# Attention outputs through DRAM to the projection, and a later place for the routing of the first three batch rows

### What does this kernel compute?

```python
# x: (4, 1024, 128); 16 heads of 8; 8 experts, hidden size 352
x = x + attn(layernorm(x))     # softmax(q k^T / sqrt(8)) v, heads side by side, @ w_o.T
n = layernorm(x).reshape(4096, 128)
scores = n @ router            # (4096, 8)
vals, idx = top_k(scores, 1)
gated = sigmoid(vals) * n      # to the chosen expert only
routed = (silu(gated @ w1[idx]) * (gated @ w3[idx])) @ w2[idx]
shared = (silu(n @ ws1) * (n @ ws3)) @ ws2
out = x + shared + routed
```

### What does the change do?

The accumulator's rows go from o_rows to DRAM by DMA and come back as attnT (heads x 8 on the partitions, tokens along the free axis), undivided. The denominators come back spread over 128 partitions; VectorE takes one reciprocal per batch row; the results go to DRAM and return, each head's row copied to its 8 partitions; GpSimd multiplies. Both transposes and the division per half are gone. The projection of both last chunks stands in the feed-forward stage. The statistics of a chunk are spread over three steps. The routing of rows 0 to 2 moves to steps 236 to 240, all 24 scatters follow at step 240, and 24 instead of 14 shared tiles stand before the first routed ones.

```diff
+INVERT_AT = {(b + 1) * NG * STEPS + 5: b for b in range(B - 1)}
+HEADS_AT = {(b + 1) * NG * STEPS + 8: b for b in range(B - 1)}
+PROJECT_AT = {(c // 2 + 1) * NG * STEPS + (10, 13)[c % 2]: c for c in range(EARLY)}
+TURN2_AT = {(c // 2 + 1) * NG * STEPS + (18, 22)[c % 2]: c for c in range(EARLY)}
+ROUTE_AT = {(c // 2 + 1) * NG * STEPS + (21, 25)[c % 2]: c for c in range(EARLY)}
+CHOOSE_AT = (ALL_UNITS - UNITS - 2 * LEAD) // 2 + 1
-PLACE_AT = COUNT_AT + 3
+PLACE_AT = COUNT_AT + 2
-TABLE_AT = ALL_STEPS - 14
-SCATTER_FIRST = 10
-S_FIRST, S_MIDDLE = 14, 10
+TABLE_AT = PLACE_AT + 1
+S_FIRST, S_MIDDLE = 24, 0
-LAST_NORM, LAST_TURN, LAST_PROJECT = 1, 2, 3
-TURN2 = {4: NCH - 2, 8: NCH - 1}
-ROUTE = {5: NCH - 2, 9: NCH - 1}
-CHOOSE_LAST, GATE_LAST, COUNT_LAST, PLACE_LAST, TABLE_LAST = 10, 11, 12, 13, 15
+INVERT_LAST = 5
+PROJECT = {9: NCH - 2, 10: NCH - 1}
+TURN2 = {13: NCH - 2, 16: NCH - 1}
+ROUTE = {14: NCH - 2, 17: NCH - 1}
+CHOOSE_LAST, GATE_LAST, COUNT_LAST, PLACE_LAST, TABLE_LAST = 18, 19, 20, 21, 22
...
+            def move_half(half):
+                b, at = divmod(half, 2 * NG)
+                g, q = divmod(at, 2)
+                sp.wait_ge(acc_copied, half + 1)
+                for j in range(HG):
+                    sp.dma_start(o_nums[b, q, g * HG + j, :, :], o_rows[32 * j:32 * j + DH, q, :]).then_inc(o_out[q], 16)
+                sp.dma_start(o_dens[b, q, g * HG:(g + 1) * HG, :], o_rows[DH:P:32, q, :]).then_inc(o_out[q], 16)
+            def gather_heads(b):
+                for q in range(2):
+                    sp.wait_ge(o_out[q], 16 * (HG + 1) * NG * (b + 1))
+                if b > 0:
+                    sp.wait_ge(proj_psum, 2 * b)
+                    sp.wait_ge(rden_ready, b)
+                sp.dma_start(den[:], o_dens[b].rearrange("q h (s e) -> (h s) q e", s=DH)).then_inc(den_in, 16)
+                sp.dma_start(attnT[:], o_nums[b].rearrange("q h d t -> (h d) q t")).then_inc(heads_in, 16)
+                sp.wait_ge(rden_ready, b + 1)
+                sp.dma_start(o_invs[b].rearrange("q h (s e) -> (h s) q e", s=DH), rden[:]).then_inc(rden_out, 16)
+                sp.wait_ge(rden_out, 16 * (b + 1))
+                if b > 0:
+                    sp.wait_ge(aT_ready, 2 * b)
+                for d in range(DH):
+                    sp.dma_start(inv[d:P:DH, :, :], o_invs[b].rearrange("q h t -> h q t")).then_inc(inv_in, 16)
...
+                    at = 2 * (b * NG + g)        # SyncE, behind load_group of each group
+                    if at > 0:
+                        move_half(at - 1)
+                        if g == 0:
+                            gather_heads(b - 1)
+                    move_half(at)
...
+            def scale_heads(c):                  # GpSimd, at HEADS_AT
+                b, q = divmod(c, 2)
+                pool.wait_ge(heads_in, 16 * (b + 1))
+                pool.wait_ge(inv_in, 16 * DH * (b + 1))
+                pool.tensor_tensor(attnT[:, q, :], attnT[:, q, :], inv[:, q, :], ALU.mult).then_inc(aT_ready, 1)
...
-            def out_transpose(half):             # TensorE, once per half
-                bank = ring_bank("turned", half, 0)
-                bank_free(pe, "turned", half, 0)
-                pe.wait_ge(acc_copied, half + 1)
-                for i in range(4):
-                    mm = pe.transpose(ps[:, bank, i * P:(i + 1) * P], o_rows[:, half % 2, i * P:(i + 1) * P],
-                                      ident[:])
-                mm.then_inc(o_psum, 1)
-            def norm(half):                      # VectorE, once per half
-                dve.wait_ge(o_psum, half + 1)
-                dve.reciprocal(rden[:], src[:, :, :, DH]).then_inc(rden_ready, 1)
-                dve.wait_ge(rden_ready, half + 1)
-                dve.tensor_tensor(dst.rearrange("p t (h d) -> p t h d", d=DH), src[:, :, :, 0:DH],
-                                  rden[:].rearrange("p t (h o) -> p t h o", o=1).broadcast_to([P, 4, HG, DH]),
-                                  ALU.mult).then_inc(norm_done, 1)
+            def invert(b):                       # VectorE, at INVERT_AT
+                dve.wait_ge(den_in, 16 * (b + 1))
+                if b > 0:
+                    dve.wait_ge(rden_out, 16 * b)
+                dve.reciprocal(rden[:], den[:]).then_inc(rden_ready, 1)
...
-                    for v in (w, w + 1):         # VectorE, each step
-                        if v < ALL_UNITS:
-                            row_max(0, v)
+                    if w < ALL_UNITS:
+                        row_max(0, w)
+                    if n - 1 in PROJECT_AT:
+                        row_stats(PROJECT_AT[n - 1], 0, CT // 2)
+                    if n - 2 in PROJECT_AT:
+                        row_means(PROJECT_AT[n - 2])
+                    if w < ALL_UNITS:
+                        row_max(0, w + 1)
```

More of the change, by code:

```diff
@@ L93, in preln_attention_moe_kernel @@
     k_parts = nc.dram_tensor("k_parts", (H, 3 * DH, B * S), BF16, kind="Internal").ap()
+    o_nums = nc.dram_tensor("o_nums", (B, 2, H, DH, CH), F32, kind="Internal").ap()
+    o_dens = nc.dram_tensor("o_dens", (B, 2, H, CH), F32, kind="Internal").ap()
+    o_invs = nc.dram_tensor("o_invs", (B, 2, H, CH), F32, kind="Internal").ap()
     x_sorted = nc.dram_tensor("x_sorted", (NT * P, D), F32, kind="Internal").ap()
@@ L136, in preln_attention_moe_kernel @@
         ident_b = sb("ident_b", [P, P], BF16)
-        rden = sb("rden", [P, 4, HG], F32)
+        den = sb("den", [P, 2, CH // DH], F32)
+        rden = sb("rden", [P, 2, CH // DH], F32)
+        inv = sb("inv", [P, 2, CH], F32)
         attnT = sb("attnT", [P, 2, CH], F32)
@@ L195, in preln_attention_moe_kernel @@
                 ring += [("scores", n + 1, p) for p in range(HG)]
-            if n % TB == 1 and n > 1:
-                ring.append(("turned", n // TB - 1, 0))
             if n % STEPS == STEPS - 4 and n // STEPS + 1 < GROUPS:
                 ring.append(("maxima", n // STEPS + 1, 0))
-            if n in TURN_AT:
-                ring.append(("attnT", TURN_AT[n], 0))
             if n in PROJECT_AT:
@@ L209, in preln_attention_moe_kernel @@
                 ring.append(("counts", 0, 0))
-        ring.append(("turned", HALVES - 1, 0))
         ring_place = {use: i for i, use in enumerate(ring)}
@@ L257, in preln_attention_moe_kernel @@
         acc_copied = sem("acc_copied")
-        o_psum = sem("o_psum")
+        o_out = [sem(f"o_out{i}") for i in range(2)]
+        heads_in = sem("heads_in")
+        den_in = sem("den_in")
         rden_ready = sem("rden_ready")
-        norm_done = sem("norm_done")
-        aT_psum = sem("aT_psum")
+        rden_out = sem("rden_out")
+        inv_in = sem("inv_in")
         aT_ready = sem("aT_ready")
@@ L290, in preln_attention_moe_kernel @@
         gated_pool = sem("gated_pool")
-        scattered = sem("scattered")
+        scattered = [sem(f"scattered{i}") for i in range(2)]
         xs_loaded = [sem(f"xs_loaded{i}") for i in range(2)]
@@ L352, in bank_free @@
                     eng.wait_ge(exp_done, n * HG + p + 1)
-                elif kind == "turned":
-                    eng.wait_ge(norm_done, n + 1)
                 elif kind == "maxima":
                     eng.wait_ge(max_kept, n + 1)
-                elif kind == "attnT":
-                    eng.wait_ge(aT_ready, n + 1)
                 elif kind == "x2":
@@ L466, in _ @@
             batch_row(B - 1, True)
+            move_half(HALVES - 1)
+            gather_heads(B - 1)
             def load_sorted(j):
@@ L479, in _ @@
             sp.wait_ge(pv_done, ALL_STEPS)
-            for first, n, tiles in zip(FIRST_SLOT, SLOTS, PHASES):
-                sp.wait_ge(scattered, 16 * tiles.stop)
+            for arrived, first, n, tiles in zip(scattered, FIRST_SLOT, SLOTS, PHASES):
+                sp.wait_ge(arrived, 16 * len(tiles))
                 for j in range(first, first + n):
                     load_sorted(j)
-                    if j - LAG >= first:
+                    if j >= LAG:
                         store_y(j - LAG)
-                for j in range(first + n - LAG, first + n):
-                    store_y(j)
+            for j in range(NT - LAG, NT):
+                store_y(j)
             for k, tiles in enumerate(FINAL_PARTS):
@@ L596, in gate_rows @@
                 pool.wait_ge(x2n_ready, stop // CT)
-                pool.wait_ge(aT_psum, stop // CT)
                 tiles = slice(first, stop)
@@ L603, in scatter @@
                 pool.indirect_dma_start(out=x_sorted, out_offset=bass.IndirectOffsetOnAxis(ap=row[:, t:t + 1], axis=0),
-                                        in_=gated[:, t, :], in_offset=None).then_inc(scattered, 16)
+                                        in_=gated[:, t, :], in_offset=None).then_inc(scattered[t // n_early], 16)
             for n in range(ALL_STEPS):
@@ L613, in _ @@
                     split_max(g + 1)
+                if n in HEADS_AT:
+                    for q in range(2):
```

(74 more changed lines are left out.)

### Where does the old version spend its time?

The page is one execution under the profiler, slowest core; times in us unless marked ns, Lnnn a source line. Parts: engine busy times, 40 slices in busy tenths (PEclk is TensorE's granted clock), DMA queues, the critical chain, the costliest instruction groups (busy, mean ns, idle before and its releaser), DMA issues.

```text
span 923.2 us, 20314 instructions
## 1 busy us (share of the span) xinstructions
PE 859.7 (93%) x7866; PEld 354.2 (38%) x7866; DVE 732.9 (79%) x989; ACT 686.7 (74%) x1346; POOL 172.0 (19%) x352
## 2 busy tenths in 40 slices
PE   4497999999999999999999999999799999999997
PEld 2132222222233222223322222323122289778877
DVE  5698899999999999999999999889891045444445
ACT  3385899999988999997899999778699944443332
POOL 5065000000022000002200000220616033100723
PEclk9599899999999999999999999989899999999999
DMA  5743920211202011120101101000001000221224
GB/s 153 122 112 94 246 54 2 54 30 25 54 1 54 2 54 31 25 47 2 37 2 37 31 7 36 2 3 1 23 9 43 1 7 30 69 59 47 72 70 123
DMA packets 53133, 43.14 MB, mean 47 GB/s; under 512 B 7888, under 2 KB 45872, under 8 KB 53040
## 3 DMA queue, kind: packets, MB, share of 16 engines
q1 hardware_dynamic: 50992, 37.66, 17.1%
q0 software_dynamic: 2048, 4.20, 1.5%
HBM read 24.92 MB, written 16.52 MB: 45 GB/s over the span
## 4 chain that ended last, share of the span: by engine, by line
PE 57%; DVE 22%; issue 11%; POOL 4%; ACT 3%; DMA 2%; SPq 0%; POOLq 0%; DVEq 0%
DVE neg_max L1218 18%; PE ps L949 17%; PE ps L895 15%; PE ps L1085 6%; PE ps L1108 5%; PE ps L1075 4%; PE ps L881 2%; ACT probs L720 2%; PE ps L830 2%; PE ps L1095 2%; PE ps L912 1%; POOL v_aug L532 1%; PE ps L967 1%; PE ps L985 1%; PE ps L835 1%
## 5 line engine op out<-in xcount | busy, mean ns | idle before, releaser
L1218 DVE TENSOR_REDUCE neg_max<-ps 128x1 f32<-128x1024 f32 x512 | 590.3, 1216 | 33.0 <-PE ps L881 32.9
L720 ACT ACTIVATE probs<-ps 128x512 f32<-128x512 f32 x1024 | 555.8, 598 | 65.3 <-PE ps L895 54.3
L881 PE MATMUL ps<-k_aug,q_aug 48*128 48x512 bf16 x1024 | 311.3, 389 | 32.8 <-DVE neg_max L1218 17.2
L949 PE MATMUL ps<-probs,v_aug 128*32 128x256 f32 x4096 | 331.1, 395 | 10.6 <-ACT o_rows L774 5.2
L895 PE MATMUL ps<-q_aug,k_aug 51*128 51x512 bf16 x1024 | 314.9, 386 | 0.7 <-DVE attn L1261 0.5
L949 PEld LDWEIGHTS ps<-probs,v_aug 128*32 128x32 f32 x4096 | 81.5, 108 | 228.1 <-issue 144.1
L895 PEld LDWEIGHTS ps<-q_aug,k_aug 51*128 51x128 bf16 x1024 | 59.5, 94 | 197.8 <-ACT probs L720 156.1
L881 PEld LDWEIGHTS ps<-k_aug,q_aug 48*128 48x128 bf16 x1024 | 58.2, 94 | 54.0 <-DVE neg_max L1218 37.6
L1397 DVE TENSOR_TENSOR probs<-probs,ps 128x352 f32<-128x352 f32 x46 | 24.0, 521 | 55.9 <-ACT probs L788 50.7
L788 ACT ACTIVATE probs<-ps 128x352 f32<-128x352 f32 (+1 forms) x78 | 37.1, 476 | 41.2 <-PE ps L1075 28.6
L559 POOL CAST max_split<-neg_max 128x32 bf16<-128x32 f32 x15 | 3.1, 209 | 339.3 <-DVE neg_max L1218 339.3
(11 more groups left out here) (128 smaller groups left out, 519.4 us busy)
## 6 DMA issues: line engine op xcount, KB each, us to landing
q_parts<-probs SPq DMA_DIRECT2D x24, 128.0 KB, 2.3
k_parts<-probs SPq DMA_DIRECT2D x24, 128.0 KB, 2.3
q_aug<-q_parts SPq DMA_DIRECT2D x32, 96.0 KB
k_aug<-k_parts SPq DMA_DIRECT2D x32, 96.0 KB
probs<-x_sorted SPq DMA_DIRECT2D x46, 64.0 KB
y_sorted<-probs SPq DMA_DIRECT2D x46, 64.0 KB, 1.5
w<-L_ffn_w_eDF SPq DMA_DIRECT2D x2, 1408.0 KB, 8.3
x_sorted<-zeros SPq DMA_DIRECT2D x7, 384.0 KB, 2.8
```

Source lines behind the costliest of these rows:

```text
L720: act.activation(probs[:, n % 2, HEAD_ORDER[p], :], ps[:, ring_bank("scores", n, p), :], ACT.Exp).then_inc(exp_done, 1)
L881: mm = pe.matmul(ps[:, tr_bank(w) + half, :], q_aug[rows, g % NG, pair, t * P:(t + 1) * P], k_aug[rows, g % NG, pair, half * CH:(half + 1) ...
L949: mm = pe.matmul(ps[32 * j:32 * j + 32, ACC, queries], v_aug[:, g % 2, t, j, :], probs[:, n % 2, j, queries], start=(t == 0 and part == 0) ...
L1218: dve.tensor_reduce(neg_max[:, w // UNITS % 2, u:u + 1], ps[:, tr_bank(w):tr_bank(w) + 2, :], mybir.AxisListType.XY, ALU.max, negate=True) ...
```

### How fast was the old version?

| | |
|---|---|
| median of 3 runs | 926.67 us (922.04 to 926.94) |
| profiled execution | 925.05 us, span 923.2 us |
| mean granted TensorE clock | 0.973 |
| TensorE busy | 859.7 us (93%) |
| VectorE busy | 732.9 us (79%) |
| ScalarE busy | 686.7 us (74%) |
| GpSimd busy | 172.0 us (19%) |
| chain that ended last | TensorE 57%, VectorE 22%, issue 11% |
| longest line of the chain | row maxima, L1218, 18% |

### Did it help?

Change in run time: -2.7%.

The changed kernel takes 902.0 us (median, 897.06 to 903.76), the kernel before 926.81 us in the same comparison: a ratio of 0.9726, interval 0.9684 to 0.9769. Faster, by about 25 us.

A forecast was written before the change was run, and what follows sets the result against it. The prediction took VectorE to bound the steps with row maxima, and TensorE the path after 742 us. Its terms, -15 + 1.5 - 8 - 4 + 3 - 1 + 4, gave about -20 from 926.7: 906 us, between 896 and 917.

The forecast's parts named there:

- its first and largest term: Attention steps with row maxima: about 28 halves lose 0.54 us of VectorE's normalisation each, 15 us off the path.
- That step: Attention steps with maxima: VectorE sets the pace; TensorE, 98.21 us busy, loses four transposes of 286 ns, should not become the bound.
- The 0.54 us that the prediction multiplied by 28: VectorE's normalisation per half: a reciprocal of 0.25 us and a product of 0.29 us, in about 28 halves with maxima.
- The place of the routing: Routing moved behind the last maximum: 8 us of VectorE freed, perhaps 4 us of idle time, about 3 us back.
- The idle time: From 600 to 665 us: VectorE idles 7.8 us while TensorE counts tokens; perhaps 4 us of it become free.
- The spread statistics: A chunk's statistics spread over steps: bring under 1 us, counted as 1 us less.
- The new reciprocals: Three new reciprocals on VectorE: give back about 1.5 us.
- The feed-forward stage: After 742 us TensorE is the path; last heads have some 20 us for four transfers; 2 us of waits there.
- the projection that moved there: Feed-forward stage: the moved projection, about 1.1 us a chunk, replaces the transposes; as many tiles follow.
- VectorE's waits for denominators: Three batch boundaries: VectorE waits in order for denominators behind the block loads, 2 us.
- the way to a slower kernel: Transfers queue behind block loads, VectorE waits at three boundaries, last heads 20 us late: about 938 us; slower by over 0.5%: 0.05.

### Why the time was predicted well and steps of it were wrong

The forecast was 906 us (896 to 917), the time 902.0. The sum was near the result by luck in part: its first and largest term rested on the wrong engine, and errors of several us on either side of other terms cancelled. A half, below, is 8 steps of attention; a batch boundary is where the projection and statistics of the last batch row fall into the steps of the next.

**The main cause is the four transposes per half that TensorE no longer does.** The prediction said that VectorE sets the pace in the steps with maxima, that its division per half was the 15 us to be won, and that TensorE, which loses its transposes too, would not become the bound. That step failed. With the transposes alone added back to the changed kernel, and no division on VectorE, two ordinary halves took 37.69 us, as in the kernel before (37.70), against 36.52 in the changed one; the attention stage grew by 17.2 us and the kernel to 916.4 us. With VectorE work like the division's alone added back they took 37.40 us, the attention stage grew by 11.5 us, and the kernel took 911.2. So before the change the transposes set the pace, at 18.85 us a half; with VectorE's division and no transposes it is 18.70 at most, and without either the loop runs at 18.26. Taking off the divisions alone would have brought nothing in these halves, the transposes alone at least 0.15 us a half (the work added back was 0.08 us heavier than the division; up to 0.23 is an estimate from that), both together 0.59. The chain that ended last agrees: TensorE has 57% of it and VectorE 22% in the kernel before, 64% and 14% with the transposes alone, 35% and 53% with VectorE's work alone. The 0.54 us that the prediction multiplied by 28 was VectorE's; TensorE's transposes happen to cost nearly the same, so the number came out near. What of the transposes paces the loop is not separated: their time on TensorE, or the bank that they take out of the three that the scores need.

What misled was the row of busy times: VectorE 98.32 us of 100 and TensorE 98.21, a difference that says nothing; TensorE's busy time in two halves even rose from 35.85 to 36.77 us, for the same 389 matmuls, when only VectorE's work was added. Two whole halves show it better: VectorE was busy for 37.48 of 37.70 us before, and for 36.69 of 37.69 with the divisions gone and the transposes there, in the same time. The halves without any maximum gave it away in the trace of before: they took 18.70 us, nearly the 18.85 of those with two maxima a step, so little of the pace could be VectorE's.

**The place of the routing** was predicted as 8 us of VectorE's work and 4 us of idle time less 3 us given back, 9 in all. Moved alone in the kernel before it brought 9.6 us between the first and the last accumulator copy (the kernel 916.5 us against 926.45), and moved back in the changed kernel it cost 12.2 us (910.5 us). VectorE's part held: in the old place it worked through the routing while TensorE waited for the next maximum, up to 4.9 us in the kernel before and 6.3 us in the changed kernel with the routing moved back. The granted clock averaged 0.89 and 0.81 in those halves, and 1.00 in the same halves with the routing in the new place. The Trainium skill says of this clock that "the default state is throttled, and activity releases the throttle" (TensorE: Matmul & The Clock Gate, What's actually happening); these halves agree. The idle time was misread, though: the 7.8 us between 600 and 665 us were put down to the counting of tokens, but 5.1 us of them lie before 637 us, ahead of any routing, in and behind the half with the statistics. There, from 600 to 610 us, VectorE was busy for 8.14 us and the granted clock averaged 0.67:

```profile
600.00:610.00 10.00, 8.82 (x62) 2.20 (x61) 8.14 (x15) 5.50 (x10) 4.45 (x14) 0.67 0.02 4
```

Only 2.7 us belong to the routing's half; so the 4 us of this term fit by luck. In the new place the half that holds the routing is 1.6 us longer than its neighbour (19.70 and 18.12 us).

**The spread statistics** were sized at under 1 us. With them in one piece again, four halves from each batch boundary on were 1.07 us longer, 3.2 us in all, so this term was mis-sized. There is a second part that the prediction did not have: the profiled run of before lost another 4.5 us in one half with statistics (28.44 us against 23.96 for the same half two rows earlier), at a granted clock of 0.82. In kernels with the statistics in one piece the clock fell at 4 of 9 boundaries, in those with spread statistics at 0 of 15. TensorE waited for a maximum at each of the 9, up to 1.2 us, and at none of the 15; the same waits came with and without a fall, so what decides between the two stays open.

**The new reciprocals** were to give back 1.5 us. The three in attention took 0.94 us each, 2.8 us of VectorE's time; what they cost the loop was not tried alone.

**The feed-forward stage** was given 2 us of waits for the last heads. It became 8.5 us longer: TensorE waited 5.3 us at the projection, and at a granted clock that fell behind the wait (0.59 on average over the next 4.2 us) the next twenty matmuls cost about 1.7 us more. This term was mis-sized: the prediction counted four transfers, but neither the wait for the reciprocal's place nor the issuing of eight loads. Denominators were back by about 711 us, but the reciprocal stood in VectorE's order behind the sixth tile, at 717.28; then came a store of 2.0 us and eight loads, issued one after the other in 5.06 us. With the reciprocal at the third tile the stage took 182.6 us instead of 189.6, and the kernel 892.6 us. That is still 1.5 us more than the 181.1 of before, and no run separated why; the prediction put the projection that moved there at nothing. The Trainium skill says of a DMA's fixed cost of about 2 us that "the receipt round trip to the target memory dominates, and HBM is the slowest target" (DMA: Bandwidth & Descriptors, Latency and other measured facts). The store to DRAM took 1.97 us and the last load 2.26 us, which agrees in size; no run here shows what part the receipt has.

**VectorE's waits for denominators** at the three batch boundaries were put at 2 us, and stood at the heart of the way to a slower kernel that the prediction named. They did not come: from 110 to 670 us VectorE's waits have no line for them.

The attention stage's 36.9 us, then: 17.2 for the transposes, 9.6 for the routing, 3.2 for the statistics, 4.5 for the clock in one half, and 1.7 in the last half, which no longer holds the transposes and the projection of the second last chunk (19.44 us before, 17.76 in the changed kernel with the transposes per half added back). The first is the difference of two traces of the changed kernel, the second of two traces of before; 0.7 us is not attributed. The 4.5 us need not come in another execution of the kernel before: with only the routing moved, that half took 26.91 us instead of 28.44, and the one two rows earlier 25.40 instead of 23.96. Against the forecast, the transposes, the statistics, the clock and the last half gave more than was counted, and the feed-forward stage took 6.5 us more.

Open is what bounds the loop now. VectorE is busy for 36.44 of 36.52 us in two halves, TensorE for 35.85, ScalarE for 35.50, and halves with no maximum at all take 18.12 us against 18.26. TensorE's stream and ScalarE's exponentials stand in one ring of three banks; which of the two holds the last 18.12 us was not separated.

### What carries over to other kernels?

Where two engines are both busy for 98%, busy time does not name the bound: put each engine's share of the removed work back alone, and measure the period of the loop, which repeats here to 0.02 us where single runs of one kernel differ by several. Check that what is put back costs the engine what was removed. A chain through DRAM moved off a full engine is worth it only if each link starts when its data is there, so place the small operations between transfers by the arrival of the data and not by a round number of tiles. Work of 8 us in one lump on an engine that TensorE waits for cost 9.6 and 12.2 us here, at a lower clock behind the wait; a stretch in which that engine idles is its place.

### What did the runs show of the hardware that was not expected?

The granted clock of TensorE differs from kernel to kernel before the first accumulator copy, where all of them run nearly the same program, and so does the time of that copy: from 20 to 60 us the changed kernel was granted 0.79 and reached the copy at 114.64 us, the one with the statistics in one piece 0.62 and 120.75 us. The two go together only roughly: at 0.74 the kernel before reached it at 114.20 us, the one with the transposes added back at 117.61. That alone is 6 us of 900, more than several of the effects above.

Row maxima of 1212 ns follow each other every 1.13 us on VectorE (six in 6.87 us, the last counted in full): the mean duration of an instruction overstates its price in a full stream.

Eight loads of 64 KB with the same shape, one for each of the eight rows of a head, took SyncE 5.06 us to issue, 0.63 us each, while four stores of 16 KB took 1.28 us, 0.32 each. For the eight loads the issue was longer than the landing of the last one, 2.26 us.
